# Attention with a feed-forward block: the first tile's attention row by row, and another order of its transfers

## The chip, the cores and the metric

The kernel runs on one core of one Trainium2 chip. The metric is the device time in microseconds of one execution, as the median of several runs.

## What is computed

Eight sequences of 256 tokens with 256 features attend to a context of the same shape, and the result goes through a gated feed-forward block with ternary weights. All arithmetic is to be that of fp32.

```python
scores = einsum('bqd,bkd->bqk', layernorm(x), ctx) / 16        # 8 x 256 x 256
scores = where(causal or key_is_padding, -inf, scores)
x = x + einsum('bqk,bkd->bqd', softmax(scores), ctx)
y = layernorm(x)
h = silu((y @ w1.T) * s1) * ((y @ w2.T) * s2)                  # 256 -> 1024
h = gelu((h @ h1.T) * t1)                                      # 1024 -> 1024
h = gelu((h @ h2.T) * t2)                                      # 1024 -> 1024
out = x + (h @ w3.T) * s3                                      # 1024 -> 256
```

## The kernel before

**Tiles and rows.** The work is four tiles of 512 tokens, each a pair of sequences ("batches" b = 0, 1). A tile has four blocks of 128 tokens, called rows r = 0 to 3; rows 0 and 1 are batch 0. Row 1 of a batch attends to 256 keys, row 0 to 128. A tile goes through the gate and up products (eight chunks), two hidden layers of eight chunks each, and the down product. The left factor is split into a high and a low part (`xn_hi`, `xn_lo`, `h_hi`, `h_lo`), and each product is made of both. While TensorE works on the hidden layers of a tile, the attention of the next tile is woven in between. For tile 0 nothing covers it: it stands ahead of everything, on the path.

**The weights** come in 22 pieces of 512 KB: pieces 0 to 3 gate and up, 4 to 11 the first hidden layer, 12 to 19 the second, 20 and 21 down. Each is first copied from its input to a DRAM tensor (`stage`, L215) and then loaded into SBUF (`load_piece`, L219), all from one queue, SyncE's, in program order; `load_piece(n)` waits for its staging, and `stage(n + 2)` is issued after it. ScalarE adds up the low halves of each piece (`test_piece`, L306), TensorE sums them over the partitions (`sum_flag`, L748) and a flag per group of pieces says whether they are exactly representable in the fast fp32r form. TensorE reads the flag before each `segment` (L738) and takes one of two branches; here it is always the fast one. So TensorE, in program order, can't pass a `sum_flag` before the tests of its group are done. The groups of pieces are (0, 1), (2, 3), (4, 5, 6), (7, 8), (9, 10, 11), (12, 13, 14), (15, 16), (17 to 21).

**The first tile's attention** (the block of lines L593 on VectorE, L383 on ScalarE, L825 on TensorE) runs in pairs of rows: statistics on VectorE (L415, L422), the reciprocal deviation on GpSimd (L285, L286), normalised rows on VectorE (L428), transposed on TensorE (L636), copied and scaled by ScalarE (L312), scores (L646), mask added and maximum taken by VectorE (L452), exponentials (L320), probabilities turned (L654) and copied, products with the values (L665), sum with x (L473), statistics again, normalised rows turned again and split into high and low. `stay_busy(n)` (L822) issues n matmuls whose result nobody reads. Transfers start in this order: x of tile 0 in halves, keys, stage 0, mask, stage 1, load 0, values, stage 2, load 1, scales, stage 3. The mask is one transfer broadcast to all partitions, and VectorE turns it into large negative numbers (L434, L440) in every tile.

## Time and profile before

| | |
|---|---|
| median of 3 runs | 377.74 us (377.5 to 378.89) |
| the profiled execution: its own time | 378.92 us |
| its span | 377.0 us, mean granted TensorE clock 0.995 |
| TensorE matmuls busy | 366.5 us (97%) |
| VectorE, ScalarE, GpSimd busy | 179.8, 146.8, 12.2 us |
| DMA moved | 33.89 MB |

The chain of waits shows what the end depended on, followed back from the last instruction. The timeline shows instructions in order with the idle time ahead of them and who ended it. A granted clock of 1.00 is 2.4 GHz and 0.50 is 1.2 GHz.

### The profile page before, as it was taken

Reading aid. Unit: us, or ns where it says so; the run is one execution under the profiler, and the core shown is the slowest. Engines: PE = TensorE matmul, PEld = TensorE weight load, DVE = VectorE, ACT = ScalarE, POOL = GpSimd, SP = SyncE. Lnnn points to the kernel's source line nnn. Section 1 sums busy time; section 2 is a strip of 40 time slices with the busy share of each in tenths; the row PEclk is TensorE's granted clock in tenths of the full one; section 3 lists DMA queues with packets and bytes.
Section 4 is the critical chain, followed back from the end, with each engine's and each line's share of the span. In section 5 each row is a group of like instructions: output and inputs, shape, how many; then the busy total and the mean of one; then the engine's idle time right before and its main releaser. Section 6 shows DMA issues by size and latency. Waiting matters only on the chain.

```text
span 377.0 us, 4866 instructions
## 1 busy us (share of the span) xinstructions
PE 366.5 (97%) x1804; PEld 309.3 (82%) x1804; DVE 179.8 (48%) x424; ACT 146.8 (39%) x247; POOL 12.2 (3%) x30
## 2 busy tenths in 40 slices
PE   7788999999999999999999999999999999999996
PEld 5577788888889888888889888888889888888886
DVE  4556554234555754424545665423456572332324
ACT  2638684585142651252123653224213473122120
POOL 3010010000010001000010001000010000000000
PEclk9899999999999999999999999999999999999999
DMA  7999989981341000000061000000000100000001
GB/s 264 338 287 336 355 284 359 339 296 39 69 143 60 2 3 0 3 0 2 2 210 43 17 2 3 0 2 3 0 2 16 47 3 2 2 2 2 2 2 57
DMA packets 11951, 33.89 MB, mean 90 GB/s; under 512 B 1440, under 2 KB 7712, under 8 KB 11552
## 3 DMA queue, kind: packets, MB, share of 16 engines
q1 hardware_dynamic: 11904, 33.18, 25.7%
q8 instruction: 39, 0.64, 0.7%
q14 instruction: 8, 0.07, 0.1%
HBM read 31.08 MB, written 13.63 MB: 119 GB/s over the span
## 4 chain that ended last, share of the span: by engine, by line
PE 93%; DMA 3%; DVE 1%; issue 1%; SPq 0%; POOL 0%; ACT 0%; DVEq 0%; POOLq 0%
PE ring L710 62%; PE ring L689 16%; PE ring L729 8%; PE att L665 3%; PE att L646 2%; DMA weights_staged<-in_weights 2%; PE att L636 2%; DMA ctx_rows<-in_ctx_rows 2%; PE att L654 1%; DVE x_attn L473 0%; DVE stats L415 0%; PE att L748 0%; SPq L195 0%; POOL rstd L286 0%; DVE xn_lo L490 0%
## 5 line engine op out<-in xcount | busy, mean ns | idle before, releaser
L710 PE MATMUL ring<-h_hi,weights 128*128 128x512 f32 x512 | 201.4, 393 | 0.2 <-issue 0.2
L710 PE MATMUL ring<-h_lo,weights 128*128 128x512 f32 x512 | 199.4, 390 | 0.0
L710 PEld LDWEIGHTS ring<-h_hi,weights 128*128 128x128 f32 x512 | 96.1, 188 | 19.9 <-issue 0.3
L710 PEld LDWEIGHTS ring<-h_lo,weights 128*128 128x128 f32 x512 | 96.1, 188 | 19.7
L359 ACT ACTIVATE act<-ring,scales 128x512 f32<-128x512 f32 x64 | 44.1, 689 | 156.4 <-PE ring L710 156.2
L526 DVE CAST h_hi<-act 128x512 fp32r<-128x512 f32 x64 | 27.3, 427 | 144.8 <-ACT act L359 131.4
L494 DVE TENSOR_TENSOR h_lo<-act,h_hi 128x512 fp32r<-128x512 f32 x96 | 66.2, 689 | 2.6
L689 PE MATMUL ring<-xn_hi,weights 128*128 128x512 f32 (+1 forms) x140 | 51.3, 373 | 1.9 <-DVE xn_lo L490 1.1
L689 PE MATMUL ring<-xn_lo,weights 128*128 128x512 f32 (+1 forms) x140 | 51.0, 371 | 0.0
L347 ACT ACTIVATE gate<-ring,scales 128x512 f32<-128x512 f32 x32 | 22.0, 688 | 37.2 <-PE ring L689 37.2
L513 DVE SCALAR_TENSOR_TENSOR act<-ring,scales,gate 128x512 f32<-128x512 f32 x32 | 24.0, 751 | 21.9 <-PE ring L689 16.4
L689 PEld LDWEIGHTS ring<-xn_hi,weights 128*128 128x128 f32 x140 | 26.4, 188 | 6.9 <-DVE xn_lo L490 1.6
L729 PE MATMUL ring<-weights,h_hi 128*128 128x256 f32 x128 | 31.1, 285 | 0.0
L729 PE MATMUL ring<-weights,h_lo 128*128 128x256 f32 x128 | 30.9, 283 | 0.0
L689 PEld LDWEIGHTS ring<-xn_lo,weights 128*128 128x128 f32 x140 | 26.4, 188 | 4.4
L729 PEld LDWEIGHTS ring<-weights,h_lo 128*128 128x128 f32 x128 | 24.6, 192 | 0.0
L729 PEld LDWEIGHTS ring<-weights,h_hi 128*128 128x128 f32 x128 | 24.6, 192 | 0.0
L306 ACT ACTIVATE scaled<-weights 128x1024 bf16<-128x1024 uint16 x22 | 23.1, 1050 | 2.7 <-DMA weights<-weights_staged 2.2
L339 ACT ACTIVATE h_hi<-act 128x512 fp32r<-128x512 f32 x32 | 20.0, 625 | 2.7 <-DVE act L513 2.7
L665 PE MATMUL att<-ctx_rows,turned 128*128 128x256 f32 x48 | 12.8, 423 | 0.3 <-DMA ctx_rows<-in_ctx_rows 0.3
L539 DVE TENSOR_TENSOR scaled<-ring,down_scale 128x256 f32<-128x256 f32 x16 | 6.8, 423 | 12.0 <-PE ring L729 12.0
L665 PEld LDWEIGHTS att<-ctx_rows,turned 128*128 128x128 f32 x48 | 10.2, 213 | 2.3 <-DMA ctx_rows<-in_ctx_rows 0.5
(55 smaller groups left out, 189.5 us busy)
## 6 DMA issues: line engine op xcount, KB each, us to landing
weights_staged<-in_weights SPq DMA_DIRECT2D x22, 512.0 KB, 6.4
weights<-weights_staged SPq DMA_DIRECT2D x22, 512.0 KB, 5.5
x_in<-in_x SPq DMA_DIRECT2D x8, 256.0 KB, 3.0
ctx_cols<-in_ctx_cols SPq DMA_DIRECT2D x4, 512.0 KB, 5.8
ctx_rows<-in_ctx_rows SPq DMA_DIRECT2D x4, 512.0 KB, 7.3
out_dram<-residual SPq DMA_DIRECT2D x16, 128.0 KB, 1.9
mask<-in_mask SPq DMA_DIRECT2D x4, 384.0 KB, 6.6
down_scale<-in_down_scale SPq DMA_DIRECT2D x1, 128.0 KB, 7.0
```

What stands on the lines that cost most here:

```text
L306: nc.scalar.activation(test_out, low, ACT.Copy, accum_out=low_sums[:, n:n + 1]).then_inc(low_summed, 1)
L339: nc.scalar.activation(h_hi[0][:, c], act32[:, c % 3], ACT.Copy).then_inc(hi_done, 1)
L347: nc.scalar.activation(gate[:, c % 2], ring[2 * c % RING][:], ACT.Silu, scale=gate_scale[:, c:c + 1]).then_inc(gate_done, 1)
L359: nc.scalar.activation(act32[:, n % 3], ring[(2 * HC + HC * layer + c) % RING][:], ACT.Gelu, scale=scale[:, c:c + 1]).then_inc(gelu_done, 1)
L494: nc.vector.tensor_tensor(h_lo[buf][:, c], act32[:, n % 3], h_hi[buf][:, c].bitcast(F32), op=ALU.subtract).then_inc(split, 1)
L513: nc.vector.scalar_tensor_tensor(out=act32[:, c % 3], in0=ring[(2 * c + 1) % RING][:], scalar=up_scale[:, c:c + 1], in1=gate[:, c % 2], op ...
L526: nc.vector.tensor_copy(h_hi[buf][:, c], act32[:, n % 3]).then_inc(hi_made, 1)
L636: ins = nc.tensor.transpose(att[b][:, at:at + P], xn[:, r, c * P:(c + 1) * P], ident[:])
L665: ins = nc.tensor.matmul(att[b][:, q * EMB:(q + 1) * EMB], probs_t[:, b, n * P:(n + 1) * P], ctx_rows[:, 2 * b + k], start=(k == 0), stop= ...
L689: ins = nc.tensor.matmul(bank[:, toks], w, part[:, k, toks].bitcast(dt), start=(k == 0 and part is xn_hi), stop=(k == EC - 1 and part is x ...
L710: ins = nc.tensor.matmul(bank[:], w, part[:, k].bitcast(dt), start=(k == 0 and part is h_hi[src]), stop=(k == HC - 1 and part is h_lo[src]))
L729: ins = nc.tensor.matmul(bank[:, 0:EMB], part[:, k, r * P:(r + 1) * P].bitcast(dt), w, start=(k == 0 and part is h_hi[0]), stop=(k == last ...
```

## The change

Three things are done to tile 0, and one to all tiles.

1. *Attention in single rows.* Tile 0 no longer goes in pairs. Rows run in the order 1, 0, 3, 2, each with its own semaphores and its own PSUM bank. The queries are the plain deviation x - mean; rstd enters in the exponential's scale and in the maximum. The mask is added by TensorE: a matmul of a row of ones with the mask row, and one of the identity with the causal triangle, both bf16, into the bank in which the scores are then accumulated. The mask of tile 0 comes as one row of 2 KB on ScalarE's queue, and GpSimd makes it.
2. *Pieces 0 and 1 land raw*, from the input right into the SBUF buffers of `gate` and `residual`; GpSimd copies them to fp32r in `h_hi1` (`first_weights`). The gate and up products of tile 0 read the copies, chunks 0 to 2 by batch, in four segments. The group (0, 1) becomes two groups of one piece. Both pieces are staged later, with pieces 9 and 10, and loaded at the end, for tiles 1 to 3.
3. *The other transfers are held* until the first half of x is in.
4. In all later tiles the queries are the plain deviation too, and the mask is made by GpSimd. x, keys and values lie in DRAM in the order in which SBUF takes them.

The core of the diff, cut:

```diff
# SyncE
+            def load_raw(n):
+                sp.dma_start(raw_pieces[n], weights_d[n]).then_inc(raw_in[n], 16)
+
             load_queries(0)
             load_keys(0)
-            stage(0)
-            load_mask(0)
-            stage(1)
-            load_piece(0)
+            sp.wait_ge(x_loaded[0], 16)
+            load_raw(0)
             load_values(0)
+            load_raw(1)
             stage(2)
-            load_piece(1)
...
+                if n in (FLAG_PIECES[HID1C][0], FLAG_PIECES[HID1C][0] + 1):
+                    stage(n - FLAG_PIECES[HID1C][0])
...
+            for n in range(2):
+                load_piece(n)
# GpSimd
+            def first_rstd_of(rows, count):
+
+                pool.wait_ge(first_moments, count)
+                cols = slice(min(rows), max(rows) + 1)
+                if count > ROWS:
+                    rstd_of(cols).then_inc(first_rstd, 1)
+                else:
+                    chain(rstd_of(cols))
+                    nc.gpsimd.tensor_scalar(neg_rstd[:, cols], rstd[:, cols], -1.0, 0.0, ALU.mult, ALU.add
+                                            ).then_inc(first_rstd, 1)
+
+            def first_mask_of(b):
+
+                if b == 0:
+                    pool.wait_ge(mask_loaded, 16)
+                nc.gpsimd.tensor_scalar(first_mask[:, b], mask[0:1, b, 0:SEQ].bitcast(I32), 0.0, MASKED,
+                                        ALU.is_equal, ALU.mult).then_inc(first_masked, 1)
+
+            def first_weights(n):
+
+                pool.wait_ge(raw_in[n], 16)
+                nc.gpsimd.tensor_copy(first_pieces[n], raw_pieces[n]).then_inc(first_copied, 1)
+
+            first_mask_of(0)
+            first_mask_of(1)
+            first_rstd_of((0, 1), 2)
+            first_rstd_of((2, 3), 4)
+            first_rstd_of((1,), 5)
+            first_weights(0)
+            first_rstd_of((0,), 6)
+            first_weights(1)
+            first_rstd_of((2, 3), 8)
             for t in range(1, TILES):
                 make_rstd(t, 0)
+                make_mask(t)
# ScalarE
-            nc.scalar.activation(probs_t[:, 1], att[1][:, 0:KEYS], ACT.Copy).then_inc(probs_evac[1], 1)
+            first_deviation(1, 1)
+            first_deviation(0, 2)
+            first_queries(1)
+            first_queries(0)
+            first_deviation(2, 4)
+            first_queries(3)
+            first_exponentials(1)
+            first_exponentials(0)
+            test_piece(0, raw_pieces[0], raw_in[0])
+            first_exponentials(3)
+            first_evacuate_probs(3)
+            first_exponentials(2)
+            first_evacuate_probs(2)
+            test_piece(1, raw_pieces[1], raw_in[1])
+            first_split(1)
+            first_split(0)
             load_table(1, ACT.Silu)
-            for n in range(*FLAG_PIECES[GATE_UP_A]):
-                test_piece(n)
-            split_xn(0)
-            act.wait_ge(flag_mm, GATE_UP_A + 1)
-            nc.scalar.activation(flag_out[0:1], flag_bank(GATE_UP_A)[0:1], ACT.Copy,
-                                 accum_out=seg_flags[0:1, GATE_UP_A:GATE_UP_A + 1]).then_inc(flag_ready, 1)
-            for n in range(*FLAG_PIECES[GATE_UP_B]):
-                test_piece(n)
+            test_piece(2)
+            first_split(3)
+            first_split(2)
+            test_piece(3)
             act.wait_ge(scales_in, 16)
 
# VectorE, the order of tile 0
+            first_moments_of(0, 2)
+            dve.wait_ge(x_loaded[1], 16)
+            first_stats_of(3, x_in)
+            first_stats_of(2, x_in)
+            first_moments_of(3, 3)
+            first_moments_of(2, 4)
+            first_deviation(3, 3)
+            first_max(1)
+            dve.wait_ge(first_rstd, 1)
+            first_neg_max(1, 1)
+            first_queries(2)
+            first_max(0)
+            first_neg_max(0, 2)
+            dve.wait_ge(first_rstd, 2)
+            first_max(3)
+            first_evacuate_probs(1)
+            first_neg_max(3, 3)
+            first_max(2)
+            first_evacuate_probs(0)
+            first_neg_max(2, 4)
+            first_inverse((0, 1), 1)
+            first_attention(1)
+            first_attention_stats(1)
+            first_moments_of(1, 5)
+            first_attention(0)
+            first_attention_stats(0)
+            first_moments_of(0, 6)
+            take_flag(GATE_UP_A)
+            first_normalise(1, 3)
+            first_inverse((2, 3), 2)
+            first_attention(3)
+            first_normalise(0, 4)
+            first_attention_stats(3)
+            first_split(1)
+            first_attention(2)
+            first_moments_of(3, 7)
+            first_split(0)
+            first_attention_stats(2)
+            first_moments_of(2, 8)
+            take_flag(GATE_UP_B)
+            for r in (3, 2):
+                first_normalise(r, 5)
+            for r in (3, 2):
+                first_split(r)
             dve.wait_ge(scales_in, 16)
             tile(0)
             for t in range(1, TILES - 1):
# TensorE: mask and a row's score, the order ahead of the first tile's products
+            def first_mask_in(b):
+
+                pe.wait_ge(first_masked, b + 1)
+                for q in (1, 0):
+                    bank = first_bank[2 * b + q]
+                    nc.tensor.matmul(bank[:, 0:(q + 1) * P], first_ones, first_mask[:, b, 0:(q + 1) * P],
+                                     start=True, stop=False)
+                    nc.tensor.matmul(bank[:, q * P:(q + 1) * P], first_ident, first_tri, start=False, stop=False)
+
+            def first_score(r):
+
+                b, q = divmod(r, 2)
+                pe.wait_ge(ctx_cols_in[b], 16)
+                pe.wait_ge(first_q[r], 1)
+                for c in range(EC):
+                    ins = nc.tensor.matmul(first_bank[r][:, 0:(q + 1) * P], q_cols[:, b, c, q * P:(q + 1) * P],
+                                           ctx_cols[:, b, c, 0:(q + 1) * P], start=False, stop=(c == EC - 1))
+                ins.then_inc(first_scores[r], 1)
+
...
-            turn_rows(0, 1, xn_turned)
+            stay_busy(6)
+            pe.wait_ge(ident_made, 1)
+            pe.wait_ge(first_consts, 3)
+            first_mask_in(0)
+            first_turn(1)
+            first_mask_in(1)
+            first_turn(0)
+            first_score(1)
+            first_turn(3)
+            first_turn(2)
+            first_score(0)
+            first_score(3)
+            first_turn_probs(1)
+            first_score(2)
+            first_turn_probs(0)
+            pe.wait_ge(ctx_rows_in, 16)
+            first_attend(1)
             pe.wait_ge(ones_made, 1)
             sum_flag(GATE_UP_A)
-            stay_busy(2)
+            stay_busy(1)
+            first_turn_probs(3)
+            first_attend(0)
+            first_attend(3)
+            first_turn_probs(2)
+            first_turn_xn(1)
+            first_attend(2)
+            stay_busy(1)
+            sum_flag(GATE_UP_B)
+            first_turn_xn(0)
+            stay_busy(3)
# TensorE: the first tile's products
-                gate_up(GATE_UP_A, (0, 1, 2))
-                sum_flag(GATE_UP_B)
-                gate_up(GATE_UP_A, (3,))
-                gate_up(GATE_UP_B, (4, 5))
+                gate_up(GATE_UP_A, (0, 1), 0)
+                first_turn_xn(3)
+                first_turn_xn(2)
+                gate_up(GATE_UP_B, (2,), 0)
+                gate_up(GATE_UP_A, (0, 1), 1)
+                gate_up(GATE_UP_B, (2,), 1)
+                sum_flag(GATE_UP_C)
+                gate_up(GATE_UP_B, (3,))
+                gate_up(GATE_UP_C, (4, 5))
                 sum_flag(HID1A)
-                gate_up(GATE_UP_B, (6, 7))
+                gate_up(GATE_UP_C, (6, 7))
```

**SyncE, start of the program, before.** Transfers by what they write and read; L215 is a staging, L219 a load of a piece:

```order
L195 DMA x_in<-in_x 128x2x256 x2
L198 DMA ctx_cols<-in_ctx_cols 128x1024
L215 DMA weights_staged<-in_weights 16x8192
L201 DMA mask<-in_mask 128x768
L215 DMA weights_staged<-in_weights 16x8192
L219 DMA weights<-weights_staged 128x1024
L204 DMA ctx_rows<-in_ctx_rows 128x4x256
L215 DMA weights_staged<-in_weights 16x8192
L219 DMA weights<-weights_staged 128x1024
L235 DMA scales<-in_scales 128x32
L215 DMA weights_staged<-in_weights 16x8192
L219 DMA weights<-weights_staged 128x1024
```

**SyncE, the same place, after** (L263 is a raw piece, L251 a staging, L255 a load):

```order
L230 DMA x_in<-in_x 128x512 x2
L234 DMA ctx_cols<-in_ctx_cols 128x512 x2
L263 DMA gate<-in_weights 128x1024
L240 DMA ctx_rows<-in_ctx_rows 128x1024
L263 DMA residual<-in_weights 128x1024
L251 DMA weights_staged<-in_weights 16x8192
L272 DMA scales<-in_scales 128x32
L251 DMA weights_staged<-in_weights 16x8192
L255 DMA weights<-weights_staged 128x1024
L251 DMA weights_staged<-in_weights 16x8192
L255 DMA weights<-weights_staged 128x1024
L251 DMA weights_staged<-in_weights 16x8192
```

The values have moved ahead of all stagings, the mask is gone from this queue, and the first staging is that of piece 2. Further on, around pieces 8 to 11:

```order
L255 DMA weights<-weights_staged 128x1024
L251 DMA weights_staged<-in_weights 16x8192
L255 DMA weights<-weights_staged 128x1024
L251 DMA weights_staged<-in_weights 16x8192 x2
L255 DMA weights<-weights_staged 128x1024
L251 DMA weights_staged<-in_weights 16x8192 x2
L255 DMA weights<-weights_staged 128x1024
L251 DMA weights_staged<-in_weights 16x8192
L234 DMA ctx_cols<-in_ctx_cols 128x512 x2
```

In two places here two stagings stand in a row: the second of each is that of piece 0 or piece 1.

**GpSimd, start of tile 0, before** (L285 and L286 are the two steps of rstd for two rows):

```order
L276 AFFINE_SELECT tri<-tri 128x128
L278 MEMSET ones 128x128
L285 TENSOR_SCALAR var_eps<-mean_var 128x2
L286 TENSOR_TENSOR rstd<-var_eps,minus_half 128x2
L285 TENSOR_SCALAR var_eps<-mean_var 128x2
L286 TENSOR_TENSOR rstd<-var_eps,minus_half 128x2
L285 TENSOR_SCALAR var_eps<-mean_var 128x2
L286 TENSOR_TENSOR rstd<-var_eps,minus_half 128x2
```

**GpSimd, from the first rstd on, after** (L337 and L338 are rstd, L353 its negative, L366 the copy of a raw piece):

```order
L337 TENSOR_SCALAR var_eps<-mean_var 128x2
L338 TENSOR_TENSOR rstd<-var_eps,minus_half 128x2
L353 TENSOR_SCALAR neg_rstd<-rstd 128x2
L337 TENSOR_SCALAR var_eps<-mean_var 128x2
L338 TENSOR_TENSOR rstd<-var_eps,minus_half 128x2
L353 TENSOR_SCALAR neg_rstd<-rstd 128x2
L337 TENSOR_SCALAR var_eps<-mean_var 128x1
L338 TENSOR_TENSOR rstd<-var_eps,minus_half 128x1
L366 CAST h_hi<-gate 128x1024
L337 TENSOR_SCALAR var_eps<-mean_var 128x1
L338 TENSOR_TENSOR rstd<-var_eps,minus_half 128x1
L366 CAST h_hi<-residual 128x1024
```

The two copies of 128x1024 stand between the rstd of row 1, that of row 0, and that of rows 2 and 3.

**TensorE, end of tile 0's attention, before** (L822 is filler, L654 turned probabilities, L665 attention, L636 turned rows):

```order
L654 MATMUL att<-ident,work 128x128 x3
L822 MATMUL ring<-h_lo 128x512
L654 MATMUL att<-ident,work 128x128 x3
L665 MATMUL att<-ctx_rows,turned 128x256 x6
L822 MATMUL ring<-h_lo 128x512 x13
L636 MATMUL att<-ident,work 128x128 x8
L748 MATMUL ring<-low_sums,ones 128x2
L822 MATMUL ring<-h_lo 128x512 x2
```

**TensorE, the same part, after** (L1047 filler, L1082 turned probabilities, L1092 attention, L1100 turned rows, L968 sums of flags):

```order
L1092 MATMUL ring<-ctx_rows,turned 128x256 x2
L968 MATMUL ring<-low_sums,ones 128x1
L1047 MATMUL ring<-h_lo 128x512
L1082 MATMUL att<-ident,work 128x128 x2
L1092 MATMUL ring<-ctx_rows,turned 128x256
L1092 MATMUL att<-ctx_rows,turned 128x256 x2
L1082 MATMUL att<-ident,work 128x128
L1100 MATMUL ring<-ident,act 128x128 x2
L1092 MATMUL att<-ctx_rows,turned 128x256
L1047 MATMUL ring<-h_lo 128x512
L968 MATMUL ring<-low_sums,ones 128x1
L1100 MATMUL ring<-ident,act 128x128 x2
```

The 13 fillers in a row are gone; attention and turned probabilities of different rows alternate, with single fillers and the sum of the flag of piece 0 among them.

## Rows read from the trace of the kernel before

**Rows 1.** Chain that ended last: start us, us, what.

```profile
14.52 2.75 PE att L665 x6
...
24.77 0.44 issue
25.21 6.01 PE ring L689 x48
...
32.20 0.45 issue
32.65 5.76 PE ring L689 x24
...
50.31 7.53 PE ring L710 x32
57.84 0.12 PE att L748 x2
...
69.86 0.12 PE att L748 x2
```

**Rows 2.** The page's costliest groups, the first of them.

```profile
L710 PE MATMUL ring<-h_hi,weights 128*128 128x512 f32 x512 | 201.4, 393 | 0.2 <-issue 0.2
```

**Rows 3.** Timeline, 0 to 25: start us, us, engine line op, idle before.

```profile
1.16 0.29 POOL L271 TENSOR_SCALAR_AFFINE_SELECT ident<-ident 128x128 f32<-128x128 f32 x1 [0.24 <-POOL ident L270]
1.40 0.10 POOL L273 MEMSET minus_half<- 128x4 f32 x1
1.44 0.20 POOL L274 MEMSET tri<- 128x128 f32 x1
...
3.54 0.75 DVE L415 BATCH_NORM_STATS2 stats<-x_in 128x6 f32<-128x256 f32 x2 [2.13 <-DMA x_in<-in_x]
...
5.86 0.73 DVE L428 TENSOR_SCALAR work<-x_in,mean_var,rstd 128x256 f32<-128x256 f32 x2 [0.50 <-POOL rstd L286]
6.17 0.70 POOL L286 TENSOR_TENSOR rstd<-var_eps,minus_half 128x2 f32<-128x2 f32 x1
...
8.04 2.79 PE L646 MATMUL att<-ctx_cols,turned 128*128 128x128 f32 x16
...
9.40 0.56 DVE L434 TENSOR_SCALAR mask<-mask 128x768 f32<-128x768 int32 x1 [1.68 <-DMA mask<-in_mask]
9.99 0.90 DVE L440 TENSOR_TENSOR mask<-mask,tri 128x128 f32<-128x128 f32 x4
...
12.21 0.49 ACT L320 ACTIVATE work<-work,neg_max 128x256 f32<-128x256 f32 x1
...
14.52 4.54 PE L665 MATMUL att<-ctx_rows,turned 128*128 128x256 f32 x12 [0.25 <-DMA ctx_rows<-in_ctx_rows]
...
16.22 1.04 ACT L306 ACTIVATE scaled<-weights 128x1024 bf16<-128x1024 uint16 x1
...
17.45 1.06 ACT L306 ACTIVATE scaled<-weights 128x1024 bf16<-128x1024 uint16 x1
...
22.17 0.73 DVE L428 TENSOR_SCALAR work<-x_attn,mean_var,rstd 128x256 f32<-128x256 f32 x2 [0.68 <-POOL rstd L286]
```

**Rows 4.** DMA in 0 to 60 us, and a window of all engines.

```profile
DMA packets 5416, 19.05 MB, mean 318 GB/s; under 512 B 767, under 2 KB 2943, under 8 KB 5170
...
4.00:8.00 4.00, 2.66 (x13) 1.64 (x13) 2.83 (x11) 0.60 (x1) 1.80 (x4) 1.00 1.06 373
```

**Rows 5.** TensorE by microsecond: length, busy, granted clock, DMA share, GB/s.

```profile
11.00:12.00 1.00, 0.30 (x2) 1.00 0.90 263
15.00:16.00 1.00, 1.00 (x4) 0.50 1.35 540
```

**Rows 6.** SyncE's queue: when the loads of pieces 11 and 14 are issued.

```profile
47.46 0.33 SPq L219 DMA_DIRECT2D weights<-weights_staged  x1
...
61.62 0.33 SPq L219 DMA_DIRECT2D weights<-weights_staged  x1
```

**Rows 7.** DMA of those two loads: KB each, us from issue to landing.

```profile
weights<-weights_staged SPq DMA_DIRECT2D x1, 512.0 KB, 6.1
...
weights<-weights_staged SPq DMA_DIRECT2D x1, 512.0 KB, 3.7
```

## What I expected before the run

> **What bounds the kernel now.** I first read the chain of work that ended last. From 32.65 us on it is TensorE almost without a break, and before that a first stretch in which TensorE waits for others [rows 1]. The group of the costliest matmuls confirms it: 512 of them with 0.2 us of idle time ahead [rows 2]. So nothing that happens in tiles 1 to 3 on other engines is worth anything, and the question is how much earlier TensorE gets into the first tile's gate and up products, which start at 25.21 us [rows 1], and whether it can stay ahead of nothing but itself after that. Second, the stretch before 25.21 in order of time, for durations [rows 3]. Third, the DMA: 318 GB/s over the first 60 us [rows 4], so a unit of 512 KB (0.524 MB; a piece of the weights, one tile's x, keys or values) costs 1.65 us and a piece that is staged and then loaded costs 3.3 us. This stream is nearly as slow as TensorE: a hidden chunk takes 3.7 us (32 matmuls in 7.53) [rows 1].
>
> **Start of the chain, the attention of tile 0.** Before: x is there at 3.54, the scores end at about 10.8, the mask arrives only at 9.40 on VectorE and costs 0.56 and 0.90, the values land at 14.5 and TensorE waits 0.25 for them, attention and normalisation follow row pair by row pair [rows 1, 3]. The change takes off: the mask pass (a 2 KB transfer and four small matmuls per batch take its place, on engines that idle there), the wait for the values (they stood behind staging 0, the mask, staging 1 and load 0; now behind x, keys and one raw piece, 4 units, that is 4 x 1.65 from about 2 us, before the first half of x is there at 3.54, and some 2 us of landing: about 10.5 instead of 14.5), and the wait of the queries for rstd (0.50 us of idle at 5.86). Walking the new order through with the durations of [rows 3] (score row of 256 keys 0.93, of 128 keys 0.47, from 2.79 for 1,536 columns; exponential 0.49 and 0.19; VectorE 0.36 to 0.44 per 128x256; a transpose pair about 0.35; an rstd 1.35 with its two waits):
> - row 1's deviation on ScalarE ends 4.95, queries 5.95, its score (keys of batch 0 are in at about 6, 1.5 units and the landing, at the 373 GB/s of [rows 4]) 7.05, maximum and negation 7.8, exponential 8.45, turned 9.5, copied 9.95, attended 11.1;
> - row 0 attended 12.2, rows 3 and 2 at 13.2 and 14.9; x_attn of row 1 at 11.65, of row 0 at 12.7; moments of row 0 at 13.3.
>
> **GpSimd then sets the pace.** Its order is rstd of row 1, copy of raw piece 0, rstd of row 0, copy of raw piece 1, rstd of rows 2 and 3. The trace has no copy of 128x1024 on it. The nearest rows bound it: memsets of 128x4 and 128x128 take 0.10 and 0.20, a slope of 0.8 ns per element, so 0.92 us for 1,024; a select of 128x128 takes 0.29, eight times that is 2.3 us [rows 3]. It reads and writes like the select but does less, so I take 1.6 and keep both ends. The rstd of row 1 ends 13.55, the copy 15.15, rstd of row 0 16.2, second copy 17.8, rstd of rows 2 and 3 waits for it and for the moments and ends 20.05. The last split of batch 0 on VectorE ends 18.35, and with 0.44 us for the segment's start [rows 1] the first gate product is at 18.8: **6.4 us earlier** than 25.21.
>
> A rule of the Trainium skill belongs here (GPSIMD Engine Reference, Performance versus the Vector engine): a body with at most two operations per element costs about 1.03 cycles per element at 1.2 GHz, which would be 0.88 us for this copy, an estimate; the sum by it would be 0.7 us better at the start. The rows leave 0.92 to 2.3.
>
> **Chunks 0 to 2.** Before, one segment of 48 matmuls takes 6.01 us, and with the waits behind it chunk 3 starts 7.44 us after the first [rows 1]. Now there are four segments and two turned rows between: 16 matmuls 2.0, transposes of rows 3 and 2 about 0.7 (normalised at 20.9), 8 matmuls 1.0, 16 matmuls 2.0, 8 matmuls 1.0, and about 0.4 for each segment switch (0.44 and 0.45 in [rows 1]), 1.6: 8.3 us, **+0.85**. The gating of chunk 3 on the product of chunk 0 is no wait: that product is ready about 25.7, chunk 3 comes at 27.1.
>
> **The clock.** TensorE ran at 1.2 GHz (granted 0.50) at 15 to 16 us, after TensorE had been busy 0.30 of the microsecond at 11 to 12 and little more until the values came at 14.52 [rows 5], and three matmuls of 256 columns then took 2.75 us where 1.4 would do by the 1.8 ns a column of the scores. The new order has fewer filler matmuls in this stretch (11 against 28) and busy shares from 11.4 to 18 of about half. Bounds: no fall below 2.4 GHz, 0; a fall over the attention products of rows 1 and 0 and over the first segment, 0.9 + 2.0 = 2.9. I take **+2.0**, nearer the upper end, because the gap before was as long and filled the same way and it did fall.
>
> **Weights: the ceiling of the gain.** Up to piece 9 the transfers ahead are fewer by two stagings and the mask: 2.75 units, 4.5 us earlier. But the stagings of pieces 0 and 1 come back with pieces 9 and 10, so ahead of piece 11 only 0.75 unit is missing (the mask): 1.2 us; from piece 12 on one unit (the next mask is a third smaller): 1.65 us. Piece 11 is issued at 47.46 and lands 6.1 us later, at 53.6 [rows 6, 7]. Its test needs ScalarE 1.24 us (the two tests at 16.22 and 17.45 in [rows 3] stand 1.23 apart), then the sum of flags in front of hidden chunk 4 stands at 57.84 [rows 1]. Slack before: 57.84 - 53.6 - 1.24 = 3.0; with 1.2 from the lighter queue the sum can come 4.1 us earlier, not more. The same for piece 14 (61.62 + 3.7, sum at 69.86 [rows 1, 6, 7]): 3.3 + 1.65 = 4.9. TensorE works through these sums in order, so whatever of the gain is over 4.1 us is lost there.
>
> **Sum.** -6.4 + 0.85 + 2.0 = -3.55 us, under the ceiling of 4.1. Tiles 1 to 3: queries no longer wait for rstd and the mask is made by GpSimd instead of VectorE (0.56 + 0.90 each tile), both hidden behind TensorE, which waits 0.2 us in 512 matmuls; 0. If that cover were gone it would cost or give at most those 1.5 us a tile. The two loads of pieces 0 and 1 at the end of the stream are issued right behind that of piece 21, and tile 0's second hidden layer and down product stand between them and tile 1. The profiled execution takes 378.92 for a span of 377.0, so 375.4 for that one; it is 1.2 above the median of 377.74, so the same sum from the median gives **374.2**.
>
> **Rivals.**
> - *The weight stream binds.* The clock holds, the first product is at 18.8 or earlier, and TensorE waits for the tests of piece 11. For: DMA engines near full all the time [rows 4], pieces in order. Time: -4.1 to -4.9, according to whether piece 11 or piece 14 is the tighter on the day, 373.2. Chance 0.24.
> - *GpSimd and VectorE get in each other's way.* The copies hold VectorE's normalisations of rows 1 and 0 off, or take 2.3 us each: the start slips by 1.5 to 2.1 us, so -2.0 to -1.4, about 376.0. Against it: VectorE's two normalisations at 5.86 ran in 0.73 while GpSimd's power ran from 6.17 to 6.87, and the same pair at 22.17, when GpSimd has nothing to do, takes 0.73 as well [rows 3]. The Trainium skill (SBUF — State Buffer, two separate sides) says the pair of ports that the two share is an exclusive lock held for a whole instruction, with the loser blocked. By that rule the second copy would hold the normalisation of row 0 for its 1.6 us, and the sum would be -1.95; the rows at 5.86 show no such hold, though on tiny operands. Chance 0.17.
> - *Slower: the stream starts late and does not catch up.* The hold makes everything behind the keys wait until x is in, 2.8 us later than before; if the early stream is bound by the delay from staging to load, not by bytes, the removed units give nothing back, and the two stagings put in at pieces 9 and 10 add 3.3. Then piece 11 lands at 59.7, its sum stands at 61.0 and not 57.84: 3.2 us slower, 380.9. It decides once piece 11 lands after 56.5. Against: DMA moves 373 GB/s at 4 to 8 us, so bytes bind there [rows 4]. Chance 0.06.
> - *Nothing comes of it.* More than 2 us of the gain go into segment switches and a clock that stays at 1.2 GHz until chunk 3: within 1.5 us of before, 377. Chance 0.06.
> - The forecast itself: -2.3 to -4.1, 0.47.
>
> **Range and chances.** The measurement tells 0.5%, 1.9 us, from no change. Forecast and stream rival lie beyond it, and about half of the port rival: 0.47 + 0.24 + 0.08 = 0.79 faster. The rest of the port rival and the fourth: 0.14 same. The third: 0.07 slower. The range goes from the outer end of the stream rival, -4.9, with a third of a unit more (0.6) for what the byte count can be off (372.2), to the slow end of the port rival, -1.3 (376.4); outside are the third and fourth and a little of the others, under 0.2. The forecast's own range is 373.6 to 375.4.
>
> **What would show it.** Right: first gate product at 18 to 20; chunk 3 at 28 to 30; values in at about 10.5; copies of 1 to 2 us on GpSimd between 13 and 18; granted clock 0.50 somewhere between 11 and 22; piece 11 landing near 52.4; from hidden chunk 5 on the same matmul times as before. Wrong: a first product after 21 (the copies or a hold of VectorE), a wait for the flags of pieces 9 to 11 above 1 us, piece 11 landing after 54, or any wait of TensorE in tiles 1 to 3.

## The result, and the profile after

| | before | changed |
|---|---|---|
| median (19 runs each, same chip) | 377.95 us | 377.06 us |
| lowest, highest | 376.83, 381.94 | 374.91, 379.49 |
| profiled execution: time, span | 378.92, 377.0 | 376.71, 374.6 |

The ratio is 0.9952, with an interval of 0.993 to 0.9973: faster by 1.8 us where 3.5 were forecast (the two medians alone differ by 0.9). The 377.06 lies outside the forecast range of 372.2 to 376.4. The two profiled spans differ by 2.4.

The chain of the changed kernel (start us, us, what) answers to [rows 1]. L907 are the gate and up products, L928 the hidden layers, L968 the sums of flags, L391 ScalarE's tests.

```profile
20.31 2.17 PE ring L907 x16
...
23.14 0.46 issue
...
33.20 0.67 ACT scaled L391
...
34.41 0.39 PE att L968 x2
34.79 0.38 issue
35.17 3.93 PE ring L907 x16
39.10 7.25 PE ring L928 x32
...
54.12 0.12 PE att L968 x2
...
114.14 14.53 PE ring L907 x64
...
194.46 7.68 PE ring L947 x64
202.14 1.09 issue
203.22 14.68 PE ring L907 x64
```

Lay it against the chain before. The first gate product moved from 25.21 to 20.31, 4.9 earlier. The first hidden layer moved from 42.75 to 39.10: only 3.65, because TensorE now stands at 34.41 for ScalarE's last test of its group. The sum ahead of hidden chunk 4 keeps all of it (57.84 to 54.12, 3.7). Tile 1 starts at 114.14 for 117.77 (3.63). Then comes something that the chain before does not have at all: at 202.14 TensorE has finished tile 1's down product, waits for nothing that the profile shows, and starts tile 2's first product 1.09 us later. So 3.63 - 1.09 - 0.15 (those 64 matmuls take 14.68 for 14.53) = 2.4, the difference of the spans. The times of the two profiled executions differ by 2.2 only (378.92 and 376.71): what a time has more than its span grew from 1.9 to 2.1.

The costliest group, which was read before as "0.2 of idle time" [rows 2], reads as well as ever; it does not contain the new gap, which stands ahead of L907.

```profile
L928 PE MATMUL ring<-h_hi,weights 128*128 128x512 f32 x512 | 201.5, 394 | 0.1
```

The timeline of the changed kernel (start us, us, instruction, idle before and who ended it) shows why the first product is at 20.31 and not at 18.8.

```profile
3.54 2.11 POOL L360 TENSOR_SCALAR scaled<-mask 1x256 bf16<-1x256 int32 x2
...
7.40 1.91 PE L1073 MATMUL ring<-ctx_cols,turned 128*128 128x256 f32 x4
...
12.49 1.10 PE L1092 MATMUL ring<-ctx_rows,turned 128*128 128x256 f32 x4 [0.23 <-DVE turned L653]
...
15.73 1.03 POOL L366 CAST h_hi<-gate 128x1024 fp32r<-128x1024 f32 x1
15.88 1.03 DVE L677 TENSOR_SCALAR act<-x_attn,mean_var,rstd 128x256 f32<-128x256 f32 x1
...
17.63 1.04 POOL L366 CAST h_hi<-residual 128x1024 fp32r<-128x1024 f32 x1
17.71 1.10 DVE L677 TENSOR_SCALAR act<-x_attn,mean_var,rstd 128x256 f32<-128x256 f32 x1 [0.21 <-POOL rstd L338]
...
20.31 0.39 PE L907 MATMUL ring<-xn_hi,h_hi 128*128 128x256 f32 x1 [0.31 <-DVE xn_lo L684]
...
27.94 0.48 PE L907 MATMUL ring<-xn_hi,h_hi 128*128 128x512 f32 x1
```

The values no longer hold TensorE up. But a score row of 256 keys takes 1.91, where the row reckoned with was 0.93 and the score row of 256 keys of batch 1, at 10.45, takes 1.03: by its durations TensorE is still at 1.2 GHz at 7.40. The granted clock that the profile prints is 1.00 for this stretch as well, but the clock's record in this trace begins only at about 10 us, so it says nothing of the time before. And each of VectorE's two normalisations takes as long as the GpSimd copy that runs beside it, 1.03 and 1.10, where a pair took 0.73 before [rows 3].

The transfers go more densely than before. In the DMA line of the first 60 us, 19.92 MB move where 19.05 did [rows 4], and packets under 2 KB fall from 2,943 to 1,207.

```profile
DMA packets 4650, 19.92 MB, mean 332 GB/s; under 512 B 821, under 2 KB 1207, under 8 KB 4384
```

SyncE's queue issues the loads of pieces 11 and 14 at these times, 4.6 and 4.0 before those of [rows 6]:

```profile
42.86 0.33 SPq L255 DMA_DIRECT2D weights<-weights_staged  x1
...
57.59 0.32 SPq L255 DMA_DIRECT2D weights<-weights_staged  x1
```

### The profile page after: what moved, and what is told of

The parts are those of the page before. It is cut to its first block, busy times and chain, and to the rows that moved or that the text cites. A ratio compares the mean times of both kernels' runs of the same rounds, so it can differ in the third digit from the quotient of the medians.

```text
span 374.6 us, 4879 instructions
## 1 busy us (share of the span) xinstructions
PE 364.7 (97%) x1797; PEld 306.8 (82%) x1797; DVE 176.9 (47%) x406; ACT 149.3 (40%) x252; POOL 28.5 (8%) x50
## 4 chain that ended last, share of the span: by engine, by line
PE 93%; issue 2%; ACT 1%; DVE 1%; POOL 1%; DMA 1%; DVEq 0%; ACTq 0%
PE ring L928 62%; PE ring L907 14%; PE ring L947 8%; PE att L858 2%; PE att L877 2%; PE att L848 1%; DMA mask<-in_mask 1%; ACT scaled L391 1%; PE ring L1073 1%; ACT gate L468 1%; PE att L866 1%; PE ring L1055 0%; ACT h_hi L458 0%; PE ring L1092 0%; POOL rstd L338 0%
## 5 line engine op out<-in xcount | busy, mean ns | idle before, releaser
L928 PE MATMUL ring<-h_hi,weights 128*128 128x512 f32 x512 | 201.5, 394 | 0.1
L928 PE MATMUL ring<-h_lo,weights 128*128 128x512 f32 x512 | 199.5, 390 | 0.0
L928 PEld LDWEIGHTS ring<-h_hi,weights 128*128 128x128 f32 x512 | 96.2, 188 | 19.9 <-issue 0.2
L928 PEld LDWEIGHTS ring<-h_lo,weights 128*128 128x128 f32 x512 | 96.2, 188 | 19.7
L907 PE MATMUL ring<-xn_hi,weights 128*128 128x512 f32 x112 | 43.7, 390 | 1.5 <-issue 1.5
L907 PE MATMUL ring<-xn_lo,weights 128*128 128x512 f32 x112 | 43.6, 389 | 0.0
L907 PEld LDWEIGHTS ring<-xn_lo,weights 128*128 128x128 f32 x112 | 21.0, 188 | 5.4 <-issue 1.2
L907 PEld LDWEIGHTS ring<-xn_hi,weights 128*128 128x128 f32 x112 | 21.0, 188 | 4.7 <-issue 0.5
L391 ACT ACTIVATE scaled<-weights 128x1024 bf16<-128x1024 uint16 x20 | 21.0, 1051 | 1.9 <-DMA weights<-weights_staged 1.5
L337 POOL TENSOR_SCALAR var_eps<-mean_var 128x4 f32<-128x4 f32 (+2 forms) x11 | 2.1, 192 | 244.3 <-DVE mean_var L552 235.2
L338 POOL TENSOR_TENSOR rstd<-var_eps,minus_half 128x4 f32<-128x4 f32 (+2 forms) x11 | 9.4, 851 | 0.9
```

The lines of the kernel that those rows point to most:

```text
L338: return nc.gpsimd.tensor_tensor(rstd[:, cols], var_eps[:, cols], minus_half[:, cols], op=ALU.pow)
L391: nc.scalar.activation(test_out, low, ACT.Copy, accum_out=low_sums[:, n:n + 1]).then_inc(low_summed, 1)
L907: ins = nc.tensor.matmul(bank[:, toks], w, part[:, k, toks].bitcast(dt), start=(k == 0 and part is xn_hi), stop=(k == EC - 1 and part is x ...
L928: ins = nc.tensor.matmul(bank[:], w, part[:, k].bitcast(dt), start=(k == 0 and part is h_hi[src]), stop=(k == HC - 1 and part is h_lo[src]))
```

## The experiments

Each kernel was timed in turns with the kernel before on its own chip. The ratio is to that one, since the chips differ (medians of before: 378.9, 378.6 and 378.7 us). Unless said otherwise the edit is made to the changed kernel.

**The changed kernel again.** No edit.

> The changed kernel as it is, once more, for a second profile. Theory A (the first tile gave all of its gain, and part is given back later): tile 1's first product again near 114.1 us, 3.6 before that of the kernel before, and again one or more idle stretches of about 1 us ahead of a product in tiles 1 to 3 that the trace puts on nobody. Theory B (the 1.09 us at 202.14 was chance): no such stretch, a span near 373.5. Theory C (the profile of before was on the slow side of its own runs, by a clock that fell to 1.2 GHz): ratio 0.993 to 0.997 again although the two profiles are 2.4 apart.

Measured 377.41 us, ratio 0.9956 (0.9921 to 0.999). Its chain has the same gap in the same place, and tile 1 at 114.17. The first theory is the one that holds for the gap; the third fits the ratio.

```profile
202.17 1.22 issue
```

**The copies ahead of the reciprocals.**

```diff
-            first_rstd_of((1,), 5)
             first_weights(0)
-            first_rstd_of((0,), 6)
             first_weights(1)
+            first_rstd_of((1,), 5)
+            first_rstd_of((0,), 6)
```

> Both raw pieces are copied on GpSimd as soon as they are in, ahead of the rstd of row 1, when GpSimd idles. If the copies cost the start their time on GpSimd's queue and hold VectorE: the two normalisations of rows 1 and 0 take 0.36 to 0.41 us and not 1.03 and 1.10, the rstd of row 0 follows its moments at once, the first gate product starts at 18.7 to 19.2 (20.31 now), and the kernel is 0.5 to 1.5 us faster than the changed one. If the copies were hidden: first product within 0.3 us of 20.31. Rival: raw piece 1 lands so late that GpSimd stands waiting and the rstd of row 1 is late: first product after 20.3.

Measured 376.05, ratio 0.9909 (0.9874 to 0.9943), 1.4 us under the changed kernel on the same chip. The timeline:

```profile
9.23 1.03 POOL L366 CAST h_hi<-gate 128x1024 fp32r<-128x1024 f32 x1 [0.87 <-DMA gate<-in_weights]
11.64 0.41 DVE L653 COPY turned<-ring 128x256 f32<-128x256 f32 x1
11.68 1.04 POOL L366 CAST h_hi<-residual 128x1024 fp32r<-128x1024 f32 x1 [1.41 <-DMA residual<-in_weights]
11.97 0.75 DVE L645 SCALAR_TENSOR_TENSOR neg_max<-row_max,neg_rstd 128x1 f32<-128x1 f32 x1
...
15.59 0.39 DVE L677 TENSOR_SCALAR act<-x_attn,mean_var,rstd 128x256 f32<-128x256 f32 x1
...
16.71 0.41 DVE L677 TENSOR_SCALAR act<-x_attn,mean_var,rstd 128x256 f32<-128x256 f32 x1
...
18.69 0.39 PE L907 MATMUL ring<-xn_hi,h_hi 128*128 128x256 f32 x1 [0.23 <-DVE xn_lo L684]
...
87.23 0.36 PE L968 MATMUL att<-low_sums,ones 128*128 128x5 f32 x2 [0.66 <-ACT scaled L391]
```

Same instruction, same shape: 1.03 and 1.10 beside a copy, 0.39 and 0.41 without one. The first product comes 1.6 earlier. Of this, 1.3 is the edit: from the first attention product to the first gate product it is 6.49 us here (12.20 to 18.69) and 7.82 in the changed kernel (12.49 to 20.31); the other 0.3 was there before. The 1.3 holds both what VectorE no longer loses and the copy that no longer stands between two rstd on GpSimd; no run takes the two apart. Beside the early copy it is a tiny instruction that waits: the negated maximum of 128x1 takes 0.75 at 11.97, up to the end of the copy, for 0.15 in the changed kernel, while the copy out of PSUM at 11.64 takes its usual 0.41. In this one execution the gain is gone again at 87.23, where TensorE waits for the last group of pieces, and the chain ahead of that sum is the line of stagings, ending in

```profile
79.74 6.18 DMA weights<-weights_staged
```

So the weight stream can bind for the last group, and not for pieces 9 to 14 as the prediction had it. It does not always: with the same order of transfers the next kernel and the one with 64 dead matmuls, below, pass this sum at 86.81 and 86.89 without a wait.

**The test of piece 4 ahead of the first Silu.** ScalarE's other two tests of the first layer stay between the gates.

```diff
-            tests = {"first layer": list(range(*FLAG_PIECES[HID1A]))}
+            test_piece(FLAG_PIECES[HID1A][0])
+            tests = {"first layer": list(range(FLAG_PIECES[HID1A][0] + 1, FLAG_PIECES[HID1A][1]))}
```

> ScalarE tests piece 4 ahead of the first Silu, where it idles 1.57 us, so the test of piece 6 comes one place earlier. If ScalarE's tests are what holds TensorE ahead of chunk 6 (0.75 + 0.38 us of idle at 34.4 and 35.2): that wait falls under 0.4, hidden layer 1 starts at 38.1 to 38.4 (39.10 now) and the time falls by 0.7 to 1.0 us. Rival: piece 4 lands only after 25 us, so the first Silu is late by up to 1 us and nothing or less than nothing is won.

Measured 376.73, ratio 0.9948 (0.9917 to 0.9978), 0.7 under the changed kernel, which these runs can't tell from nothing. The profile can: in the chain TensorE passes the sum of that group in 0.12 with no wait, and tile 1 comes 1.4 earlier than at 114.14 (the gap at tile 2 is there, 1.12):

```profile
33.86 0.12 PE att L969 x2
...
112.78 14.53 PE ring L908 x64
```

**Without the hold of the transfers.** The wait for the first half of x is taken out of SyncE's program.

```diff
             load_keys(0)
-            sp.wait_ge(x_loaded[0], 16)
             load_raw(0)
```

> The wait of SyncE's queue for the first half of x is taken out, so raw piece 0 is issued about 0.7 us after the keys instead of at 3.32. If the hold protects x and the keys: x lands later by 0.3 us or more, and the first product starts later; the time grows by up to 0.5 us. If the hold costs nothing and gives nothing (the bytes ahead are the same): x at the same time within 0.1, time the same within 0.5 us. In both cases the weights land up to 0.6 us earlier, which nobody waits for.

Measured 377.36, ratio 0.9954 (0.9923 to 0.9985), the same as with the hold: it is worth nothing that these runs can tell.

**The kernel before, again.**

> The kernel before, once more, with a profile and the granted clock of each execution. If its profile on record was on the slow side by chance: a span of 375.5 to 376.5, tile 1's first product at 116 to 117 instead of 117.77, and no fall of the clock in the attention stage; executions with a mean clock of 0.995 are 1 to 1.5 us slower than those with 1.0. If not: the same span within 0.5 us, the clock at 0.50 around 15 us again, and then the whole difference of 1.8 us to the changed kernel is what the first tile wins less what is lost later. No idle stretch of 1 us in tiles 1 to 3 by either.

Measured 378.61, ratio 0.9997 (0.9965 to 1.0028). Its profile is another execution than the one on which the forecast was built. Its chain:

```profile
14.04 1.56 PE att L665 x6
...
23.46 6.01 PE ring L689 x48
...
116.06 14.53 PE ring L689 x64
...
204.05 14.53 PE ring L689 x64
```

The first product is at 23.46, not 25.21, and tile 2 starts at 204.05, not 205.76: the execution of [rows 1] was 1.7 us behind its own kernel. It had gone to 1.2 GHz at 15 us [rows 5], and this one did not: its attention products at 14 took 1.56 for the 2.75 of [rows 1]. That is 1.2 of the 1.7; the rest is that they started at 14.04 for 14.52, where the values had landed later.

**The copies early and the two stagings after all others.** The copies as above, and:

```diff
-                if n in (FLAG_PIECES[HID1C][0], FLAG_PIECES[HID1C][0] + 1):
-                    stage(n - FLAG_PIECES[HID1C][0])
...
+            for n in range(2):
+                stage(n)
             for n in range(2):
                 load_piece(n)
```

> The copies early, and pieces 0 and 1 staged at the end of the stream, behind piece 21, instead of with pieces 9 and 10. If the stream of weights is what ate the 1.6 us that the early copies won at the first product (the sum for the last group stood at 87.23, at the end of a chain of stagings): the pieces from 11 on land about 3 us earlier, that wait goes, tile 1's first product comes at 112.3 to 113.2 (114.00 with the copies early alone), and the time falls by 0.8 to 1.7 us against it. Rival: ScalarE's tests hold the same sums anyway, tile 1 within 0.4 us of 114.0.

Measured 375.91, ratio 0.9915 (0.9883 to 0.9948), no better than the 0.9909 of the early copies alone, though tile 1 starts at 113.15, as forecast. The sum of the last group no longer waits, but the test of the first layer does:

```profile
33.39 0.39 PE att L968 x2
...
87.18 0.12 PE att L968 x2
```

**64 matmuls that never run.** They stand in the branch of the gate and up segment of chunks 4 and 5 that is taken only where the flag isn't zero, which here never happens. All they do is to make TensorE's program longer.

```diff
                 with pe.Else():
                     products(F32)
+                    if flag == GATE_UP_C and not padded:
+                        padded.append(1)
+                        stay_busy(64)
```

> The changed kernel with 64 matmuls (128 instructions with their weight loads) in the branch of chunk 4's segment that is never taken, so that only the place of TensorE's later instructions in memory changes. If the 1.1 to 1.8 us of idle at the first product of tile 2 is a fetch of instructions that falls on a bad place: it moves or goes away, and the time changes by 1 us or more either way. If it is a wait that the program asks for: the same stretch at the same product, time the same within 0.5 us.

Measured 375.33, ratio 0.9906 (0.9873 to 0.9938). The chain passes tile 2's start without a gap, 193.18 + 7.67 = 200.85:

```profile
112.86 14.53 PE ring L907 x64
...
193.18 7.67 PE ring L947 x64
200.85 14.53 PE ring L907 x64
```

Shorter losses stand elsewhere instead: 0.50 of "issue" behind the sum of flags at 64.34, and at tile 3 a start 0.16 late with 64 matmuls in 14.79 for 14.53. In this execution TensorE was also at 2.4 GHz earlier. The timeline shows the score row in 1.03 and the first product at 18.36, although the normalisations are held exactly as in the changed kernel (1.03 and 1.10 again):

```profile
6.60 1.03 PE L1078 MATMUL ring<-ctx_cols,turned 128*128 128x256 f32 x4
...
18.36 0.39 PE L907 MATMUL ring<-xn_hi,h_hi 128*128 128x256 f32 x1 [0.32 <-DVE xn_lo L684]
```

That makes a cold start worth 20.31 - 18.36 = 1.95 us, and all of it is there at the first attention product (10.53 for 12.49).

**Four repairs, without the dead matmuls**: copies early, stagings late, piece 4's test early, and tile 0's mask row made by VectorE (the same `tensor_scalar`, ahead of its wait for the second half of x).

> All edits together: copies early, pieces 0 and 1 staged at the end, piece 4 tested ahead of the first Silu, and the mask row of tile 0 made by VectorE instead of GpSimd, whose two operations take 2.11 us. First gate product at 17.6 to 18.5, hidden layer 1 at 36 to 37, tile 1 at 110.8 to 112. Time 1.5 to 3 us under the changed kernel. Rival: keys of batch 0 land only at about 7.2 and set the first score whatever the mask does, first product no earlier than 18.6; and a wait for the stream or for ScalarE eats the rest, under 1.5 us.

Measured 376.45, ratio 0.9935 (0.9909 to 0.9962): not the 1.5 to 3 us that were expected, and no better than the early copies alone. The first product is at 18.79 and tile 1 at 112.53, both later than expected; its gap at 200.52 is 1.09, its score row took 1.91. The rival's wait for the stream is there too: ScalarE stands 1.71 us for the landing of piece 5, at 27.02, and holds up the gating that TensorE waits for ahead of 29.66. The mask row brought the first mask matmul from 4.76 to 4.59, and the first attention product to 12.30, where the kernel with the early copies and GpSimd's mask had 12.20. So GpSimd's 2.11 us for it were not the bound.

**Ten fillers at the start, for six.**

```diff
-            stay_busy(6)
+            stay_busy(10)
```

> The changed kernel with ten filler matmuls at the start again instead of six. In its two profiles the scores of row 1 took 1.91 us for 512 columns and the clock's record begins only at 10.1 to 10.3 us, while the execution with 64 dead matmuls had 1.03 us and a record from 4.6: the first attention products run at 1.2 GHz until about 10 us. If the four missing fillers are the cause: record from 4.6 or 8.1, scores of row 1 in 1.03 or begun at 1.2 GHz and ended at 2.4, first gate product at 18.5 to 19.8 although the fillers end 1.7 us later (6.1), median 0.3 to 1.5 us lower. Rival: the clock rises by chance and the fillers only delay the mask matmuls: first product at 20.8 to 21.5, 0.5 to 1 us slower.

Measured 377.65, ratio 0.9981 (0.9956 to 1.0006): no gain. The score row takes 1.03 and the first product comes at 19.63, as expected; but the gap at tile 2 is the longest of all, and behind these 2.83 us of idle time the clock fell:

```profile
201.42 2.83 issue
204.25 16.37 PE ring L907 x64
```

In the windows of that profile the granted clock is 0.50 from 205 to 207, and the 64 matmuls of 14.53 take 16.37. Its mean clock is 0.995, and half of its twelve runs show that.

**16 matmuls that never run**, the edit of the 64 with another number.

> As with 64 dead matmuls, but 16. If the place of the instructions decides about the idle stretch at tile 2's first product: it is at another place or of another length than 1.1 us; whether the time falls or not can't be said ahead. If the first run with dead matmuls had none by chance: 1.0 to 1.8 us of idle at the same product again.

Measured 374.56, ratio 0.9878 (0.9837 to 0.9919). No gap, and this in an execution that started cold (score row 1.78, first product 19.75). Its span is 1.8 under that of the changed kernel: 1.24 for the gap with its slower matmuls, and 0.56 for the first product.

```profile
193.89 7.67 PE ring L947 x64
201.57 14.53 PE ring L907 x64
```

**Copies early, stagings late, piece 4's test early, and the 64.**

> Copies early, pieces 0 and 1 staged at the end, piece 4 tested ahead of the first Silu, and 64 dead matmuls. No idle stretch at tile 2's product, tile 1 at 111 to 113 by whether the clock rises at 4.6 or 10 us, span 371 to 372.5, median 374 to 374.8, ratio 0.986 to 0.990 to the kernel before. If the stretch comes back: median 375 to 375.8.

Measured 374.05, ratio 0.9884 (0.9841 to 0.9927), the lowest median of all. The chain has neither the wait for the test of the first layer, nor that for the last group, nor the gap. But the early start, with the first product at 16.94, meets another limit. ScalarE waits 1.54 us for piece 4, up to 22.77, and 2.13 for piece 5, up to 26.62; the gating behind these tests comes late, and TensorE waits 0.71 and 1.71 for it, up to 29.26:

```profile
29.26 3.94 PE ring L908 x16
33.20 0.12 PE att L974 x2
...
86.16 0.12 PE att L974 x2
...
112.13 14.53 PE ring L908 x64
...
192.44 7.67 PE ring L948 x64
200.12 14.53 PE ring L908 x64
```

**The same with ten fillers.**

> The same with ten fillers at the start. If these raise the clock earlier more often: median 0.3 to 1.5 us under that with six. If they only delay: 0.5 to 1 us over it.

Measured 374.92, ratio 0.9883 (0.9841 to 0.9925). So the ten fillers gave neither of the two differences that were expected. In the profiled execution the granted clock was 0.50 from 32 to 34 us, after TensorE had been busy 0.40, 0.00 and 0.46 of the microseconds from 28 to 31, and 16 matmuls that take 3.94 in the kernel above took 5.53:

```profile
30.54 5.53 PE ring L908 x16
```

## Why the prediction was wrong

Two steps failed: the 0 for tiles 1 to 3, and the execution from which the sum was taken. That the first tile still came out as forecast was luck.

**The step "tiles 1 to 3: 0" failed.** It looked at engines, and no engine was late. The gap of about 1.1 us ahead of tile 2's first product is in all seven profiles of the changed kernel and its variants with six fillers and no dead code (0.99 to 1.81), at 2.83 with ten fillers, and in neither of the two of before. It is in none of the four with dead matmuls. Since 16 matmuls that never run take it away, it depends on where TensorE's instructions lie, not on what they do. That it is a late fetch of instructions is my reading, and the traces fit it without proving it. Besides the program's own transfers they hold transfers of instructions, most of 16 KB. In the seven profiles one of them ends 1.2 to 1.5 us ahead of the late product (200.86 to 201.96 in the changed kernel), and where it ends last, at 202.42 without the hold, the gap is longest, 1.81. But the second profile of the kernel before has one from 202.82 to 203.96, and its product starts at 204.05 without a gap. Which fetch it is, and by what rule, stays open. The prediction named "any wait of TensorE in tiles 1 to 3" as what would prove it wrong, but gave it no price and no rival.

**The base was a chance.** The sum was made against one execution of 378.92 and then taken off the median. But that execution was 1.7 us late from the first tile on, 1.2 of it by a fall of the clock, and the new order's start was compared with it. Against the undisturbed execution of before, the changed kernel gains 116.06 - 114.14 = 1.9 us at tile 1, loses 1.2 at tile 2 and ends 0.7 earlier (375.3 against 374.6 of span). The runs say it too: on the chip of the first four experiments 21 of 35 runs of before had a mean clock under 0.997, and 3 of 12 of the changed kernel (in the runs of the result, 1 of 19). Among those that had not, the medians are 378.0 and 377.0. So about 1 us of the gain is work saved; the rest I put down to falls that have become rarer, and why they have is not shown.

**A loss outside the span had no term.** In the medians of the runs a time is 1.80 to 1.84 us more than its span for the kernel before, and 2.05 to 2.11 for the changed kernel and every variant: a quarter of a microsecond of the gain, from a source that no run shows.

**The first tile** came to -3.63 where the sum said -3.55, by other terms. The sum had -6.4 + 0.85 + 2.0; the profiles have -4.90 for the first product, +0.19 for chunks 0 to 2, nothing for a later fall of the clock, and +1.06 from chunk 3 to the first hidden layer, for which the prediction had no term.

- *The first product at 18.8: it was 20.31, 1.5 late.* The walk used hot durations from the first score on, but TensorE was at 1.2 GHz until about 10 us. The first score row took 1.91 for 0.93 (the row at 10.45 took 1.03), and x_attn of row 1 ended at 14.20 for 11.65. Cold costs 1.95 by the profile with the 64. That the clock term of +2.0 has nearly this size is luck: it stood for a fall over the attention products, and nothing fell between 11 and 22 us; the clock came late. Two terms of the walk were too long and gave part of it back: the copy took 1.03 for 1.6, and the first product started 0.04 behind the last split, where 0.44 had been taken for the segment's start. The Trainium skill's rate (GPSIMD Engine Reference, Performance versus the Vector engine) made an estimate of 0.88, nearer than my choice.
- *The port rival's mechanism was real.* I had argued against it with the normalisations beside an rstd of 128x2. Beside a copy of 128x1024 they took 0.65 and 0.7 longer, and ended 0.15 us after the copy. Putting the copies early takes both back, with the first product 1.3 earlier. This is what the Trainium skill says (SBUF — State Buffer, two separate sides: an exclusive lock for a whole instruction); the trace agrees, 0.39 alone and 1.03 beside a copy of 1.03. The rival's time, 376.0, was nearer than the forecast's and still a microsecond short, as it knew nothing of the gap.
- *Chunks 0 to 2 at +0.85: it was +0.2*, from 7.44 to 27.94 - 20.31 = 7.63. Only the first switch of segments shows idle time in the chain, 0.46, where 1.6 was taken for four.
- *The weights as a ceiling of 4.1 at piece 11.* Not reached: its load was issued 4.6 earlier, not 1.2. The byte count took the rate of before; with x, keys and values in SBUF's order there are fewer small packets and more MB in the same time. That this is the cause was not tried by itself. Where the stream did hold TensorE up was elsewhere: for the last group in one profile of the early copies, and for pieces 4 and 5 once the start was early and piece 4's test stood first (2.4 us of TensorE's time in the kernel with the lowest median).
- *Not in the prediction at all:* ScalarE's three tests ahead of the first hidden layer. They were hidden by the late start; at 27.94 for chunk 3 they were not, and 1.0 of the 4.7 gained there was lost at 34.41. Putting one of them early gives it back (1.4 at tile 1).

The slower rival, a stream that starts late and stays late, did not come: the hold is worth nothing either way. No profile of the changed kernel or a variant shows a fall at the attention products, as "granted clock 0.50 somewhere between 11 and 22" asked.

The version with 16 dead matmuls and no other edit (0.9878) and the one with three repairs and 64 (0.9884) are both 1.2% under the kernel before, where the changed kernel is 0.4% to 0.5%. Their intervals overlap, so what the repairs add to the dead matmuls can't be told from these runs; the profiles say why. With the repairs the first product comes 1.4 earlier than with the 64 dead matmuls alone (16.94 for 18.36), and the first hidden layer at the same time (37.09 and 37.10), as pieces 4 and 5 take the 1.4 back. Without the dead matmuls the repairs gave 0.2% to 0.5% (0.9935, 0.9915 and, for the copies alone, 0.9909, against 0.9956), and these intervals overlap too. Nor is all of the 0.8% from 0.9956 to 0.9878 shown to be the gap, whose 1.24 us are 0.3%: the two ratios are of two chips, and the second of six runs. A rival stands untested. In the three profiles with dead matmuls and six fillers the clock's record begins at 4.7, 8.8 and 5.1 us, and in the seven without at 9.3 to 10.6. An earlier rise is worth up to 1.95 us; whether the layout brings it or chance did stays open.

## What to carry to other kernels

Give GpSimd's large copies to a stretch in which VectorE is idle or reads PSUM, not to the moment before its next SBUF pass. Where a change is worth 1%, take two profiles of the base before making a sum on one: here the two were 1.7 us apart at the first product, most of it one fall of the clock. After every change of a long TensorE program look for idle time marked "issue" at places that the change did not touch, and try a few dead instructions there before judging the change.

## What the runs showed of the hardware

- A VectorE `tensor_scalar` of 128x256 from SBUF to SBUF takes 0.39 us alone, and 1.03 to 1.10 when a GpSimd cast of 128x1024 (1.03 us) runs beside it. A VectorE instruction of 128x1 on SBUF takes 0.75 for 0.15 beside such a cast. A copy of 128x256 out of PSUM takes 0.41 with it and without.
- GpSimd's `tensor_scalar` on one partition, 256 int32 to bf16, takes 2.11 us for two, about as long each as a cast of 128x1024. VectorE does two of them in 0.45.
- TensorE's clock rises at quite different times in executions of the same code: in the kernel before, its record begins at 4.5 us in one profile and at 7.7 in the other. Ten fillers instead of six gave hot scores in both profiles that have them, but no shorter time; 6 of 12 runs then had a mean clock of 0.995, for 3 of 12 with six on another chip.
- With 16 matmuls that are never executed an idle time of 1.09 us, far from them in the program, was gone. Idle time of 1.0 to 2.8 us at this place came and went with the layout alone.
